# Layer 0's transposes through five PSUM banks, other step places in layers 0, 1 and 3, and layer 3's operand copies on VectorE

## The chip, the cores and the metric

The kernel runs on one NeuronCore of one Trainium2 chip, as one launch. The metric is the device time of that launch in microseconds. TensorE, VectorE, ScalarE and GpSimd are called PE, DVE, ACT and POOL, as in the profile; SP issues the DMAs. The eight batches are worked through in four pairs, one pair after the other, and the four pairs look alike in the trace.

## The reference, cut to what matters

Four graph attention layers act in turn on `x` (8 batches, 2048 nodes, 64 features) with one 0/1 adjacency `adj` (8 x 2048 x 2048). Each layer adds its input and normalizes.

```
x = LN(x + L0(x, adj)); x = LN(x + L1(x, adj)); x = LN(x + L2(x, adj)); x = LN(x + L3(x, adj))
L0: Wh = x W;  e_ij = leaky(src_i + dst_j, 0.2), masked; softmax over j; att Wh + x W_res; elu; LN with gamma, beta
L1: f = x W1 + b1; e_ij = leaky(f1_j + f2_i, 0.01), masked; softmax over i (columns); coefs f; elu
L2: 4 heads: s = leaky(q k^T / 8, 0.2), masked; softmax over j; mean over heads of prop v; leaky 0.2
L3: cos = beta (x x^T) / (|x_i| |x_j| + bias), masked; softmax over i (columns); P x
```

## The kernel before

Everything of a pair of batches lies in SBUF; the mask of a pair (2 x 2048 x 2048 bytes) is made once, in layer 0. In the code the layers are `NODES`, `LINE`, `ATTEND`, `COSINE`, here layers 0 to 3. A **stage** is one layer of one batch; `k % 8` numbers the stages of a pair: 0 and 1 are layer 0 for the first and the second batch, 2 and 3 layer 1, 4 and 5 layer 2, 6 and 7 layer 3. A stage walks over 16 tiles of 128 rows (layer 2: 64, four heads). The four engine programs are written out in the same loop order and meet only through semaphores, so each engine runs strictly in its own program order.

**Layers 0 and 2 (`Rows`).** For tile n ACT makes the leaky logits (layer 0: L865, 128x2048), DVE makes mask rows from the adjacency (L305, layer 0 only) and adds the mask with a running minimum (L978), ACT takes the exponential (L884), PE transposes the 128x2048 result in four chunks of 128x512 into PSUM (L771), DVE evacuates chunks 0 and 2 (L1000) and ACT chunks 1 and 3 (L896), and PE multiplies with the nodes (L785). The transposes of both layers go through a ring of three banks: the chunk that comes third after another waits until that one is evacuated.

**Layers 1 and 3 (`Columns`).** Step n has two PSUM items of 128x1024. PE puts the mask (L1119) and, in layer 3, the dot products (L1110) there; DVE combines them with ACT's row (L1270 in layer 1, L1288 in layer 3); ACT takes the exponential (L1211) with its row sum; DVE scales the values (L1257); PE multiplies (L1133). ACT also makes the next rows: one pass L1187 in layer 1, two passes (L1204 Ln, L1207 Exp) in layer 3.

**Side work.** Two kinds run beside a stage's loop. `FINISH_SLOTS[k % 8]` lists at which half-step (slot) of stage k each **finish step** of the stage before is issued (elu, residual, layernorm: DVE and ACT in turn, each waiting for the last, through `finished`). Layer 0's finish has 15 steps, f0 to f14: f0 L467 and L537, f1 L540, f2 L470, f3 L411 to L415, f4 L435, f5 L418 and L420, f6 L438 and L440, f7 L423 to L429, f8 L475 and L478, f9 L482, and f10 to f14 as f3 to f7. `UNIT_SLOTS[k % 8]` lists where the **operand units** of the next stage are issued: PE makes a 512-column block (L329 transposes of the nodes, L333, L339, L345, L349 or L354) and ACT or DVE evacuates it (L367 to L394). `UNITS_BY_ACT` says which units ACT evacuates. In layers 0, 1 and 3 a step has two slots, 2t at its start and 2t + 1 at its end; in layer 2 it has one. The diagonal matrix of the norms (L400, DVE) is made just ahead of unit 4 of layer 3, whose matmul (L354) reads it.

The PSUM places that matter: `PAIRS` are banks 0 to 3 (layer 1's and 3's items, layer 2's scores), `C0` banks 4 and 5 (layer 1's and 3's products), `SIDE` banks 6 and 7, layer 0's side units use banks 0 and 1.

Of the kernel before, what the change touches and what calls it, by code (L numbers as in the profile page):

```python
# [14 lines left out]
BANK = 512  # L15
# [12 lines left out]
def build(nc, x, adj, w0, w0_t, a0, gamma, beta, w1, w1_t, b1, a1, ba1, a2, ba2,  # L28
          wv, bv, wq_t, bq, wk_t, bk, cos_beta, cos_bias, out):
    B, N, D = x.shape  # L30
    T = N // P
# [7 lines left out]
    with ctx:  # L39
# [67 lines left out]

        ps = ctx.enter_context(nc.psum_tensor("ps", [P, 8 * BANK], F32))

        S0, T0, O0, C0 = 0, N, N + 3 * BANK, N  # L110
        PAIRS = (0, 2 * BANK)
        SIDE = (6 * BANK, 7 * BANK)
        TURN = 3

        landed = sem("landed")
        zeroed = sem("zeroed")
# [99 lines left out]
        def finished_before(k):  # L216
# [2 lines left out]

        FINISH_SLOTS = (  # L220
# [8 lines left out]
        )  # L229
        TURN_SLOTS = (1, None, None, 8, 4, None, None, 6)  # L230
        UNIT_SLOTS = (
# [8 lines left out]
        )  # L240
        UNITS_BY_ACT = ((0, 2, 4, 6), (0, 2, 4, 6), (), (), (0,), (), (0, 2, 4, 6), (0, 2, 4, 6))

        def finish_steps(k, h):
            return [f for f, slot in enumerate(FINISH_SLOTS[k % PAIR]) if k > 0 and slot == h]
# [1 line left out]
        def turn_here(k, h):  # L246
            return k > 0 and TURN_SLOTS[k % PAIR] == h
# [11 lines left out]
        def unit_by_act(k, u):  # L259

            layer = layer_of(k + 1)
            if layer in (NODES, LINE) and u >= 8 or layer == ATTEND and u >= 4:
                return False
            return u in UNITS_BY_ACT[k % PAIR]

# [368 lines left out]
        class Rows:  # L634
# [49 lines left out]
            def table(self):  # L684

                self.at, self.freed = {}, {}
                order = []
                for n in range(self.steps):
                    k, h = self.k0 + n // self.stage, n % self.stage
                    if self.heads:  # L690
                        if turn_here(k, h):
                            for bank in range(2):
                                order.append((("folded", k, bank), (finished, finished_before(k - 1) + 4 + bank)))
                        for j, u in units_at(k, h):
                            order.append((("side", k, u), out_by_unit[j, u]))
                    if self.quad_of(n) is not None:
                        for up in range(2):
                            order.append((("query", n // GROUP, up), (u_out, self.query_count(n // GROUP, up))))
                    for c in range(len(self.chunks)):
                        order.append((("turn", n, c), self.evacuated(n, c)))  # L700
                    if n >= FOLD and n % FOLD == 2:
                        order.append((("fold", n // FOLD - 1), (r_fold_out, self.g0 + n // FOLD)))
                    if n >= FOLD and n % FOLD == 3:
                        order.append((("back", n // FOLD - 1), (r_mixed, self.g0 + n // FOLD)))
                g = self.steps // FOLD - 1
                for key, at in ((("fold", g), SIDE[0]), (("back", g), SIDE[1])):
                    self.at[key], self.freed[key] = at, None
                for g, (key, reader) in enumerate(order):
                    self.at[key] = T0 + (g % TURN) * BANK
                    self.freed[key] = order[g - TURN][1] if g >= TURN else None  # L710

            def await_bank(self, pe, key):

# [348 lines left out]

        class Columns:

            def __init__(self, q, cosine):
                self.q, self.cosine = q, cosine
                self.k0 = q * PAIR + (6 if cosine else 2)
                self.steps = 2 * T
                self.n0 = q * (4 * T) + (2 * T if cosine else 0)
                self.i0 = q * (8 * T) + (4 * T if cosine else 0)  # L1070
                self.e0 = q * (8 * T) + (4 * T if cosine else 0)
                self.l0 = q * (2 * T)
                self.heads = False
                self.rows_before = (q + 1) * (2 * T * (1 + HEADS)) if cosine else q * (2 * T * (1 + HEADS)) + 2 * T
# [18 lines left out]
        def columns_tensor(pe, r):  # L1093
            cosine, n0 = r.cosine, r.n0
# [52 lines left out]
            def lead(n):  # L1147
                if n == 0:
                    if cosine:
                        pe.wait_ge(r_leaky, r.rows_before * 2)  # L1150
                    for u in (-2, -1):
                        pe.wait_ge(*out_by_unit[r.k0, units_before(r.k0) + u])
                    items(0)
# [192 lines left out]

        layers = []
        for q in range(B // 2):
            layers += [Rows(q, False), Columns(q, False), Rows(q, True), Columns(q, True)]

        def in_turn(eng, rows, columns):

# [98 lines left out]
```

## Time and profile before

| | us |
|---|---|
| three runs | 5539.22, 5542.12, 5545.42 (median 5542.12) |
| profiled execution | 5532.2, span on the core 5530.4 |
| busy in the span: PE, ACT, DVE | 5062.0 (92%), 4632.6 (84%), 4204.1 (76%) |
| layer 0 of the second pair, 1414.5 to 1629.5 | 215.0 |
| layer 1, 1629.5 to 1792.5 | 163.0 |
| layer 2, 1792.5 to 2584.8 | 792.3 |
| layer 3, 2584.8 to 2783.1 | 198.3 |

A layer's stretch is taken from ACT's first exponential of it to the first of the next layer. Busy time of an engine in such a stretch, and what ended its idle time, say which engine sets that layer's pace; an idle time of another engine costs nothing.

### The profile page before, as it was taken

The page shows a single profiled execution, that of the slowest core. Times are in us where ns is not written, and L with a number is a line of the kernel's source. Part 1 is how long each engine was busy: PE and PEld are TensorE (multiplying, and loading weights), DVE is VectorE, ACT ScalarE, POOL GpSimd, SP SyncE. Part 2 cuts the span into 40 slices and gives each one's busy share as a digit, 9 for nine tenths or more (in the row PEclk, how much of TensorE's full clock was granted, in tenths as well). Part 3 has the DMA queues.
Part 4 walks back from the last instruction along what each step waited for, and adds up shares of the span by engine and source line. Part 5 has one row for each costly group of instructions (what it writes and reads, how often), then busy time and mean ns, then how long its engine had stood idle before and what let it go on. Part 6 is the DMA issues. An engine that isn't in the chain of part 4 may idle for free. (4 is left out here: it accounts for less than half of the span.)

```text
span 5530.4 us, 89943 instructions
## 1 busy us (share of the span) xinstructions
PE 5062.0 (92%) x36012; PEld 2975.8 (54%) x36012; DVE 4204.1 (76%) x7013; ACT 4632.6 (84%) x4919; POOL 24.1 (0%) x16
## 2 busy tenths in 40 slices
PE   6789999998878999999877899999987789999997
PEld 5545666654544666665354466665535446656543
DVE  6887778776888877877588877787769887777765
ACT  6888888889887888888987888888898788888888
POOL 0000000000000000000000000000000000000000
PEclk9989999999999999999998999999999999999999
DMA  4300000000420000000051000000005100000000
GB/s 151 107 1 1 1 1 1 1 1 24 153 84 1 1 1 1 1 1 1 24 175 62 1 1 1 1 1 1 1 27 188 47 1 1 1 1 1 1 1 8
DMA packets 55390, 149.16 MB, mean 27 GB/s; under 512 B 38208, under 2 KB 38592, under 8 KB 38592
## 3 DMA queue, kind: packets, MB, share of 16 engines
q1 hardware_dynamic: 54976, 143.41, 7.6%
q8 instruction: 288, 4.72, 0.4%
q14 instruction: 126, 1.03, 0.1%
HBM read 139.20 MB, written 4.19 MB: 26 GB/s over the span
## 5 line engine op out<-in xcount | busy, mean ns | idle before, releaser
L1000 DVE COPY turned<-ps 128x512 f32<-128x512 f32 x1792 | 1139.7, 685 | 677.1 <-PE ps L771 675.0
L771 PE MATMUL ps<-ident,probs 128*128 128x128 f32 x10240 | 1315.9, 281 | 189.0 <-DVE turned L1000 91.0
L771 PEld LDWEIGHTS ps<-ident,probs 128*128 128x128 f32 x10240 | 1107.1, 141 | 687.3 <-issue 391.8
L875 ACT ACTIVATE probs<-ps,head_bias 128x1024 f32<-128x1024 f32 x1024 | 1138.0, 1112 | 332.0 <-PE ps L745 322.1
L884 ACT ACTIVATE probs<-probs,lowest 128x2048 f32<-128x2048 f32 x640 | 1284.1, 2006 | 4.3 <-DVE lowest L978 4.3
L785 PE MATMUL ps<-turned,nodes 128*64 128x256 f32 x10240 | 1261.2, 389 | 0.0
L745 PE MATMUL ps<-feat_t,query 64*128 64x512 f32 x4096 | 1027.5, 613 | 4.2 <-DVE lowest L1270 2.8
L785 PEld LDWEIGHTS ps<-turned,nodes 128*64 128x64 f32 x10240 | 687.7, 138 | 395.3 <-issue 118.9
L988 DVE CUSTOM_DVE_ANT_0 probs<-probs,mask,lowest 128x1024 f32<-128x1024 f32 x512 | 657.8, 1285 | 76.4 <-DVE lowest L988 3.0
L896 ACT ACTIVATE turned<-ps 128x512 f32<-128x512 f32 x768 | 452.7, 602 | 213.5 <-PE ps L771 213.4
L988 DVE CUSTOM_DVE_ANT_0 probs<-probs,mask 128x1024 f32<-128x1024 f32 x512 | 622.5, 1216 | 5.3 <-ACT probs L875 5.3
L745 PEld LDWEIGHTS ps<-feat_t,query 64*128 64x128 f32 x4096 | 372.3, 187 | 434.0 <-issue 412.8
L1133 PE MATMUL ps<-turned,v_norm 128*64 128x512 f32 x2048 | 531.5, 643 | 44.8 <-DVE v_norm L1257 31.8
L1211 ACT ACTIVATE turned<-turned,lowest 128x2048 f32<-128x2048 f32 x256 | 509.1, 1989 | 6.2 <-DVE lowest L1270 5.3
L1288 DVE CUSTOM_DVE_ANT_0 turned<-ps,probs 128x1024 f32<-128x1024 f32 x128 | 156.7, 1224 | 239.4 <-ACT probs L1207 166.3
L1187 ACT ACTIVATE turned<-query,row_bias 128x2048 f32<-128x2048 f32 x128 | 254.8, 1994 | 52.8 <-PE ps L1133 52.7
L978 DVE CUSTOM_DVE_ANT_0 probs<-probs,mask 128x2048 f32<-128x2048 f32 x128 | 292.6, 2286 | 4.9 <-ACT probs L865 3.5
L1204 ACT ACTIVATE probs<-query,cos_cols,norms 128x2048 f32<-128x2048 f32 x128 | 266.3, 2080 | 0.0
L1133 PEld LDWEIGHTS ps<-turned,v_norm 128*64 128x64 f32 x2048 | 131.6, 143 | 245.2 <-issue 183.2
L865 ACT ACTIVATE probs<-query,row_bias 128x2048 f32<-128x2048 f32 x128 | 256.7, 2009 | 4.0 <-DVE lowest L1288 2.2
L1207 ACT ACTIVATE probs<-probs 128x2048 f32<-128x2048 f32 x128 | 244.5, 1910 | 4.1
L1119 PE MATMUL ps<-ident_b,mask 128*128 128x128 fp8e5 x2048 | 159.3, 229 | 68.1 <-DVE lowest L1270 67.5
(145 smaller groups left out, 3877.2 us busy)
## 6 DMA issues: line engine op xcount, KB each, us to landing
adj_in<-in_adj SPq DMA_DIRECT2D x128, 1024.0 KB, 4.8
nodes<-in_x SPq DMA_DIRECT2D x8, 512.0 KB, 4.2
out<-tmp_a SPq DMA_DIRECT2D x8, 512.0 KB, 3.8
wv_sb<-in_wv SPq DMA_DIRECT2D x2, 64.0 KB, 2.2
probs<-in_wq_t SPq DMA_DIRECT2D x2, 64.0 KB, 2.5
probs<-in_wk_t SPq DMA_DIRECT2D x2, 64.0 KB, 2.4
probs<-in_bv SPq DMA_DIRECT2D x1, 128.0 KB, 3.0
w_sb<-in_w SPq DMA_DIRECT2D x2, 32.0 KB, 2.0
```

Of the source, the lines that this page charges most:

```text
L745: mm = pe.matmul(ps[:, S0 + col:S0 + col + BANK], query[rows, head % 2, t * P:(t + 1) * P], feat_t[rows, s, col:col + BANK], start=True, s ...
L771: mm = pe.transpose(ps[:, at + u * P:at + (u + 1) * P], probs[:, r.slot(n), j * P:(j + 1) * P], ident[:])
L785: mm = pe.matmul(ps[half:half + D, O0:O0 + 2 * P], nodes[:, s, j, :], turned[:, p % 2, j, :], start=(j < 2), stop=(j >= T - 2))
L875: act.activation(probs[:, r.slot(n), cols], ps[:, S0 + hf * HALF:S0 + (hf + 1) * HALF], ACT.Prelu, bias=head_bias[:, s, t, head:head + 1], ...
L884: act.activation(probs[:, r.slot(n), :], probs[:, r.slot(n), :], ACT.Exp, bias=lowest[:, n % SLOTS, 1:2], scale=-1.0, accum_out=denom[:, t ...
L896: act.activation(turned[:, p % 2, j0:j0 + size, (n % 2) * P:(n % 2 + 1) * P], ps[:, at:at + size * P].rearrange("p (a b) -> p a b", a=size ...
L978: dve.tensor_tensor_reduce(row, row, mask[:, s, t, :], GROW, HIGHEST, ALU.add, ALU.min, lowest[:, n % SLOTS, 1:2]).then_inc(r_masked, 2)
L988: dve.tensor_tensor_reduce(row, row, mask[:, s, t, hf * HALF:(hf + 1) * HALF], GROW, first, ALU.add, ALU.min, lowest[:, n % SLOTS, hf:hf + ...
L1000: dve.tensor_copy(turned[:, p % 2, j0:j0 + size, (n % 2) * P:(n % 2 + 1) * P], ps[:, at:at + size * P].rearrange("p (a b) -> p a b", a=siz ...
L1133: mm = pe.matmul(ps[up * D:(up + 1) * D, C0 + bank * BANK:C0 + (bank + 1) * BANK], v_norm[:, n % GROUP, :], probs_t[:, n % GROUP, q * BANK ...
L1204: act.activation(dst, query[:, s, :], ACT.Ln, bias=cos_cols[:, 1:2], scale=norms[:, s, t:t + 1]).then_inc(c_ln, 1)
L1211: act.activation(probs_t[:, n % GROUP, :], probs_t[:, n % GROUP, :], ACT.Exp, bias=lowest[:, n % 2, 2:3] if cosine else lowest[:, n % 2, 1:2],
```

## The change

The transposes of layer 0 rotate through banks 2 to 6 instead of 4 to 6 (layer 2 keeps three); since banks 2 and 3 are then also layer 1's, PE waits for the four evacuations of layer 0's last tile before it writes layer 1's first item. The slot tables are rewritten: the finish steps of stages 0, 1 (issued in stages 1, 2), 5 and 6 (issued in stages 6, 7), and the units in all stages but stage 5. ACT's share of the evacuations: layer 3's second batch (`k % 8` = 6) and the next pair's layer 0 (7) go to DVE altogether, also the kernel's first operands; unit 1 of layer 1's first batch and unit 7 of layer 3's first batch go to ACT, unit 0 of layer 2's second batch to DVE.

```diff
-        S0, T0, O0, C0 = 0, N, N + 3 * BANK, N
+        S0, O0, C0 = 0, N + 3 * BANK, N
-        TURN = 3
+        TURN_BANKS = {False: tuple(i * BANK for i in range(2, 7)), True: tuple(i * BANK for i in range(4, 7))}
...
         FINISH_SLOTS = (
...
-            (7, 8, 8, 9, 10, 11, 12, 13, 14, 15, 16, 17, 18, 19, 20),
-            (3, 4, 5, 6, 7, 8, 9, 10, 11, 12, 13, 14, 15, 15, 15),
+            (8, 9, 9, 10, 11, 12, 13, 14, 15, 16, 17, 19, 20, 21, 22),
+            (3, 3, 4, 4, 5, 6, 7, 8, 10, 12, 12, 14, 14, 15, 15),
...
-            (3, 4, 5, 6, 7, 8, 9),
-            (8, 9, 10, 11, 12, 13, 14),
+            (3, 4, 5, 8, 9, 9, 12),
+            (8, 9, 10, 11, 12, 13, 17),
...
         UNIT_SLOTS = (
...
-            (21, 21, 22, 22, 23, 23, 26, 26, 26, 26, 27, 27),
-            (17, 18, 19, 20, 21, 22, 23, 24, 25, 25, 26, 29),
-            (14, 15, 16, 17, 19, 20, 21, 22, 23),
+            (23, 23, 24, 24, 25, 25, 28, 28, 29, 29, 30, 30),
+            (17, 18, 19, 20, 22, 23, 24, 25, 26, 27, 29, 32),
+            (14, 15, 17, 18, 20, 21, 22, 23, 24),
...
-            (13, 14, 15, 16, 19, 20, 21, 22),
+            (11, 14, 15, 17, 19, 23, 26, 27),
...
-        UNITS_BY_ACT = ((0, 2, 4, 6), (0, 2, 4, 6), (), (), (0,), (), (0, 2, 4, 6), (0, 2, 4, 6))
+        UNITS_BY_ACT = ((0, 2, 4, 6), (0, 1, 2, 4, 6), (), (), (), (7,), (), ())
...
-                    self.at[key] = T0 + (g % TURN) * BANK
-                    self.freed[key] = order[g - TURN][1] if g >= TURN else None
+                    self.at[key] = TURN_BANKS[self.heads][g % len(TURN_BANKS[self.heads])]
+                    back = g - len(TURN_BANKS[self.heads])
+                    self.freed[key] = order[back][1] if back >= 0 else None
...
                 if n == 0:
                     if cosine:
                         pe.wait_ge(r_leaky, r.rows_before * 2)
+                    else:
+                        for c in range(4):
+                            pe.wait_ge(*r.rows.evacuated(2 * T - 1, c))
```

Below L706 the changed kernel's lines are one to seven higher than those of before (L771 is L772, L1211 is L1216).

On ACT, in the middle of layer 3's first batch, where the operands of the second batch are evacuated (L367 and L371 are those evacuations), there stood before:

```order
L1207 ACTIVATE probs<-probs 128x2048
L367 ACTIVATE probs<-ps,beta_scale 128x512
L371 ACTIVATE feat_t<-ps 128x512
L1211 ACTIVATE turned,denom<-turned,lowest 128x2048
L1204 ACTIVATE probs<-query,cos_cols,norms 128x2048
L1207 ACTIVATE probs<-probs 128x2048
L367 ACTIVATE probs<-ps,beta_scale 128x512
L371 ACTIVATE feat_t<-ps 128x512
L1211 ACTIVATE turned,denom<-turned,lowest 128x2048
```

and now, at the same steps:

```order
L1212 ACTIVATE probs<-probs 128x2048
L1216 ACTIVATE turned,denom<-turned,lowest 128x2048
L1209 ACTIVATE probs<-query,cos_cols,norms 128x2048
L1212 ACTIVATE probs<-probs 128x2048
L1216 ACTIVATE turned,denom<-turned,lowest 128x2048
```

Nothing but the three passes of each step is left on ACT there; the evacuations stand in DVE's order.

On DVE, in layer 1's first batch, at steps 6 to 8 of the loop, where the finish of layer 0's second batch ends its first normalization and starts the second (f8 to f10), there stood before:

```order
L475 TENSOR_TENSOR tmp_a<-tmp_a,gamma_row 128x1024
L478 TENSOR_TENSOR tmp_a<-tmp_a,beta_row 128x1024
L482 TENSOR_TENSOR tmp_a<-nodes,tmp_a 128x1024
L1270 ISA turned,lowest<-ps,turned 128x1024
L1270 ISA lowest 128x1
L1270 ISA turned,lowest<-ps,turned,lowest 128x1024
L1270 ISA lowest 128x1
L1252 RECIPROCAL inv<-denom 128x1
L1257 TENSOR_SCALAR v_norm<-mixed,inv 128x64
L411 TENSOR_REDUCE stat_a<-tmp_a 128x16
L413 TENSOR_SCALAR stat_a<-stat_a 128x16
L415 TENSOR_TENSOR tmp_a<-tmp_a,stat_a 128x1024
```

and now:

```order
L475 TENSOR_TENSOR tmp_a<-tmp_a,gamma_row 128x1024
L478 TENSOR_TENSOR tmp_a<-tmp_a,beta_row 128x1024
L1275 ISA turned,lowest<-ps,turned 128x1024
L1275 ISA lowest 128x1
L1275 ISA turned,lowest<-ps,turned,lowest 128x1024
L1275 ISA lowest 128x1
L1257 RECIPROCAL inv<-denom 128x1
L1262 TENSOR_SCALAR v_norm<-mixed,inv 128x64
L482 TENSOR_TENSOR tmp_a<-nodes,tmp_a 128x1024
L411 TENSOR_REDUCE stat_a<-tmp_a 128x16
L413 TENSOR_SCALAR stat_a<-stat_a 128x16
L415 TENSOR_TENSOR tmp_a<-tmp_a,stat_a 128x1024
```

The last step's mean and subtraction (f10) now come directly behind f9, ahead of the next step's items (L1270) and not behind them.

On PE, in layer 1's second batch, where the operands of layer 2 are made (L345 is unit 4, each L349 one of units 5 to 8), there stood before:

```order
L1133 MATMUL ps<-turned,v_norm 64x512 x4
L345 MATMUL ps<-wv_sb,feat_t 128x4 x16
L349 MATMUL ps<-feat_t,mix_sb 128x512
L1119 MATMUL ps<-ident_b,mask 128x128 x16
L1133 MATMUL ps<-turned,v_norm 64x512 x4
L349 MATMUL ps<-feat_t,mix_sb 128x512 x2
```

and now:

```order
L1135 MATMUL ps<-turned,v_norm 64x512 x4
L345 MATMUL ps<-wv_sb,feat_t 128x4 x16
L1121 MATMUL ps<-ident_b,mask 128x128 x16
L1135 MATMUL ps<-turned,v_norm 64x512 x4
L349 MATMUL ps<-feat_t,mix_sb 128x512 x2
```

Unit 5 no longer stands between unit 4 and the next step's mask and product.

## Rows read from the trace of the kernel before

**Rows 1.** Stretches of the second pair, layers 0 to 3: busy us by engine.

```profile
core 0: us, PE busy (x) PEld busy (x) DVE busy (x) ACT busy (x) POOL busy (x), PEclk, DMA share, GB/s
1414.50:1629.50 215.00, 166.71 (x1308) 115.92 (x1308) 188.49 (x235) 176.46 (x200) 0.00 (x0) 0.94 0.43 149
1629.50:1792.50 163.00, 132.65 (x978) 66.48 (x976) 131.41 (x259) 131.79 (x112) 0.00 (x0) 0.91 0.00 1
1792.50:2584.80 792.30, 785.79 (x5530) 479.44 (x5530) 605.61 (x990) 656.20 (x776) 2.90 (x1) 1.00 0.00 1
2584.80:2783.10 198.30, 176.36 (x1182) 78.63 (x1178) 124.90 (x269) 192.69 (x144) 2.90 (x1) 0.96 0.07 21
```

**Rows 2.** Waits in layer 0, second pair: total us, times, longest.

```profile
PE ps L771 <- DVE turned L1000: 25.0, 10, 5.8
...
DVE turned L1000 <- PE ps L771: 10.4, 30, 4.1
...
DVE feat_t L373 <- PE ps L329: 2.5, 2, 1.3
```

**Rows 3.** Timeline at layer 0's first tile: start, us, engine, line [idle before].

```profile
1423.06 1.28 DVE L1000 COPY turned<-ps 128x512 f32<-128x512 f32 x2
...
1424.95 0.60 ACT L896 ACTIVATE turned<-ps 128x512 f32<-128x512 f32 x1 [4.67 <-PE ps L771]
```

**Rows 4.** PE's timeline at layer 0's last tiles.

```profile
1613.15 2.00 PE L339 MATMUL ps<-w_sb,feat_t 64*128 64x65 f32 x16
1615.08 2.10 PE L771 MATMUL ps<-ident,probs 128*128 128x128 f32 x16
```

**Rows 5.** Timeline of ACT, then DVE, in layer 1's first batch.

```profile
1669.88 1.06 ACT L435 ACTIVATE tmp_b<-tmp_a 128x1024 f32<-128x1024 f32 x1 [7.60 <-DVE tmp_a L415]
...
1676.73 0.21 ACT L438 ACTIVATE stat_a<-stat_b 128x16 f32<-128x16 f32 x1 [1.93 <-DVE stat_b L420]
...
1674.84 0.16 DVE L1252 RECIPROCAL inv<-denom 128x1 f32<-128x1 f32 x1 [2.42 <-ACT turned L1211]
...
1677.23 0.17 DVE L423 SCALAR_TENSOR_TENSOR root<-stat_a 128x16 f32<-128x16 f32 x1 [0.53 <-ACT stat_a L440]
```

**Rows 6.** Waits in layer 1, second pair.

```profile
ACT turned L1187 <- PE ps L1133: 13.1, 7, 6.6
```

**Rows 7.** Timeline at the longest of them, layer 1's second batch.

```profile
1757.89 3.73 PE L345 MATMUL ps<-wv_sb,feat_t 64*128 64x4 f32 x32
...
1761.49 1.93 PE L349 MATMUL ps<-feat_t,mix_sb 64*128 64x512 f32 x2
...
1763.35 1.89 PE L1119 MATMUL ps<-ident_b,mask 128*128 128x128 fp8e5 x16
...
1765.17 3.55 PE L1133 MATMUL ps<-turned,v_norm 128*64 128x512 f32 x8
...
1768.77 2.00 ACT L1187 ACTIVATE turned<-query,row_bias 128x2048 f32<-128x2048 f32 x1 [6.63 <-PE ps L1133]
```

**Rows 8.** The same place as a stretch: busy us by engine, granted clock behind POOL.

```profile
1761.60:1768.40 6.80, 6.80 (x27) 2.64 (x26) 3.83 (x8) 0.54 (x2) 0.00 (x0) 0.50 0.00 0
```

**Rows 9.** ACT's groups in layer 3's first batch, 2584.8 to 2688.5: busy, mean ns | idle.

```profile
L367 ACT ACTIVATE probs<-ps,beta_scale 128x512 f32<-128x512 f32 x2 | 1.3, 670 | 0.0
L371 ACT ACTIVATE query<-ps 128x512 f32<-128x512 f32 x2 | 1.2, 597 | 2.8 <-PE ps L354 2.8
L371 ACT ACTIVATE feat_t<-ps 128x512 f32<-128x512 f32 x2 | 1.2, 587 | 0.0
```

**Rows 10.** ACT's timeline in layer 3's second batch, second pair, then fourth pair.

```profile
2737.63 2.00 ACT L1211 ACTIVATE turned<-turned,lowest 128x2048 f32<-128x2048 f32 x1
...
2744.02 1.99 ACT L1211 ACTIVATE turned<-turned,lowest 128x2048 f32<-128x2048 f32 x1
...
5477.03 1.99 ACT L1211 ACTIVATE turned<-turned,lowest 128x2048 f32<-128x2048 f32 x1
...
5482.94 1.99 ACT L1211 ACTIVATE turned<-turned,lowest 128x2048 f32<-128x2048 f32 x1
```

**Rows 11.** DVE's copies of the same shape, whole span.

```profile
L373 DVE COPY feat_t<-ps 128x512 f32<-128x512 f32 x92 | 62.7, 686 | 32.6 <-PE ps L329 32.6
```

More of the change, by code:

```diff
@@ L1063, in build, with __init__ @@
         class Columns:
-            def __init__(self, q, cosine):
-                self.q, self.cosine = q, cosine
+            def __init__(self, rows, cosine):
+                q = rows.q
+                self.rows, self.q, self.cosine = rows, q, cosine
                 self.k0 = q * PAIR + (6 if cosine else 2)
@@ L1348, in build @@
         for q in range(B // 2):
-            layers += [Rows(q, False), Columns(q, False), Rows(q, True), Columns(q, True)]
+            for heads in (False, True):
+                rows = Rows(q, heads)
+                layers += [rows, Columns(rows, heads)]
         def in_turn(eng, rows, columns):
```

6 rows, old and new, of the table UNIT_SLOTS are left out of this document.

## The prediction

> **What bounds the kernel now.** I read the stretches of one pair first, since the four pairs repeat; then, in each stretch, the waits and the timeline of the engine that is busiest there. No one engine sets the whole time [rows 1]. Layer 2 belongs to PE: 785.8 of 792.3 us busy, at full clock, so what moves on the other engines there is worth nothing. Layer 3 belongs to ACT: 192.7 of 198.3, while DVE is busy for 124.9. Layer 0 is a matter of DVE (188.5 of 215.0) with ACT close behind (176.5). In layer 1 nobody is full: PE 132.7, DVE 131.4, ACT 131.8 of 163.0, so some 31 us of a pair's layer 1 are waits of one engine for another. What can be won lies in layer 3's ACT work, in layer 1's waits, and in the 26.5 us that DVE is idle in layer 0.
>
> In layer 0 PE waits 25.0 us a pair for DVE's evacuations, and this is the wait that a longer ring of banks takes away. But DVE waits only 10.4 us for PE's transposes there [rows 2]: PE mostly stands still while DVE works without a pause.
>
> **Layer 3's evacuations.** In the first batch ACT makes six evacuations, 1.3 + 1.2 + 1.2 = 3.7 us, and stands idle 2.8 us for unit matmuls [rows 9]. How much of it the path pays is seen in the second batch, where one copy is added to a step: exponentials lie 2744.02 - 2737.63 = 6.39 us apart with it, and 5482.94 - 5477.03 = 5.91 in the fourth pair, which has no next pair to prepare [rows 10]. So a copy of 0.58 costs the path 0.48, and six cost 3.7 - 6 x 0.1 = 3.1. Of the idle 2.8 I give back half: the units behind the diagonal matrix now come singly, but PE still waits for DVE to make that matrix, and then the next step's items come late. That is 4.5 a pair, 18.0 in four (bounds 2.0 and 5.9 a pair). The second batch gives 4 x 0.48 = 1.9 in three pairs, 5.8 in all. On DVE the same copy takes 686 ns against 587 to 597 on ACT [rows 11, 9]; DVE has 198.3 - 124.9 = 73 us of idle time to hide it in [rows 1]. Were that cover gone, ten copies of 0.7 would cost 7 us a pair. The finish steps moved in this layer run under the same cover: DVE may wait for ACT's logarithm in the shared slot 9, up to two ACT passes, and has that much left in a step. The store of the finished nodes goes out later on SP's queue, well ahead of the next pair's loads.
>
> The Trainium skill (Advanced Engine Details and Errata, TRN2 Errata) speaks against this part: ScalarE sits closer to PSUM, and is to be used accordingly. The two rows agree, by 0.1 us a copy. By that rule the copies would stay on ACT, and the move would lose 10 x 0.1 x 4 = 4 us; by rows 10 it wins 24, because in this layer ACT's time is the path and DVE's is not.
>
> **Layer 1, first batch: the finish of layer 0.** Here ACT stands 7.60 us before f11, since f10 is issued behind the next items on DVE, and 1.93 before f13; DVE in turn stands 2.42 and 0.53 [rows 5]. In the new order f9 and f10 are one slot, ahead of the items, and f12 stands one slot ahead of f13. DVE carries this stretch, so what is safely won is its own idle time, 2.95; with ACT's second wait, which ends because f12 is early, it is 4.9. I take 4.5 a pair, 18 in all; bounds 1.5 (half of DVE's idle time comes back elsewhere: f2 and f3 now stand ahead of items too, and f2 has to wait for ACT's f1) and 9.5 (both of ACT's waits).
>
> **Layer 1, the units.** ACT waits 13.1 us a pair for PE's products, 6.6 of it once [rows 6]. That once is unit 4 (3.73) with unit 5 (1.93) right behind it, then mask and product [rows 7], at half clock [rows 8]. The new order puts unit 5 behind the product, so the product comes 1.9 us earlier: 7.7 in all, bounds 0 (PE pays it a step later) and 6.6. The other six waits, 6.5 together, come from slots with two units; most units now have a slot of their own. I take a third, 2.0 a pair, 8 in all; bounds 0 and 6.5. If PE pays for a unit in the wrong place, the next thing late is the product, then ACT's next row, which may run only three products ahead.
>
> **Layer 0.** At its first tile ACT stands 4.67 us because the fourth chunk's bank waits for DVE's copy at 1423.06, which lies behind mask work [rows 3]. With five banks that chunk is transposed at once. But the finish work that follows is DVE's, and ACT only arrives earlier where it waits for DVE again. What five banks can shorten is DVE's 10.4 for transposes, less its longest single wait of 4.1 at the layer's end, where nothing is left to do [rows 2]: 6.3 at most, and I take half, 3.2; with unit 1 on ACT (0.7 off the engine that is full) and a little lost at the end, 3.5 a pair, 14 in all. The end speaks against it: units 8 to 11 stood before the transposes of the last tiles but one, two groups of 2.00 [rows 4], and now the last two stand before the last tile's transposes and wait for DVE's copies of the two ahead. Bounds: minus 4.0 (both groups on the path, nothing won) and 10.4 + 2.5 = 12.9 (with the wait for units' transposes gone too).
>
> **The rest.** The added wait puts layer 1's first masks behind the last evacuations. What is behind it on PE is the last product; those who wait are DVE's first item and ACT. The masks take up to 1.89 [rows 7], and ACT's first row of layer 1 takes 2.00 after the same evacuation, so they are hidden: bounds 0 and 1.9, I take 0.3 a pair, 1.2 lost. Layer 2's changed units: PE's work is the same, so nothing; bounds plus and minus one copy, 0.7 a pair. The first operands: four copies 0.1 longer, once.
>
> **Sum.** 18.0 + 5.8 + 18 + 7.7 + 8 + 14 - 1.2 = 70 us. The profiled execution took 5532.2, 9.9 less than the median of the three runs; it would take 5462. Against the median, 5542.1 - 70 = 5472.
>
> **Rivals.** First, *the ring was the bound of layer 0*: the 25.0 us of PE's waits come back in each pair, 100 in place of 14, and the time is 5386. For it: these waits are PE's longest there. Against it: DVE cannot give more than its 26.5 idle [rows 1], and most of that ends for other reasons [rows 2]. The Trainium skill (Perfetto Trace Analysis, Identifying Performance Opportunities, Optimization Strategy) says that a gap which repeats can mean too few buffers in PSUM, on the engine that should be saturated; by the trace that engine is DVE, and the gap is PE's. Chance 0.06.
>
> Second, *only layer 3 pays*: in layers 0 and 1 the waits move with the steps, as DVE has the same work, and PE's units cost the same wherever they stand. Then 24 - 1 is won: 5519. For it: the three engines of layer 1 are equally busy, so each wait removed may show up at the next engine. Against it: DVE's and ACT's waits in rows 5 come from order alone. Chance 0.14.
>
> Third, on the other side, *PE falls to the lower clock in layer 1*. Behind the added wait PE stands idle at the layer's start, and singly placed units leave it short pauses. At 0.50 of the clock, 1.2 GHz, a step's mask and product take 1.89 + 3.55 = 5.44 [rows 7, 8], where ACT's two passes take 4.0: 1.44 lost a step. Sixteen steps more at that clock cost 23 a pair, 92 in all: 5472 + 92 = 5564. It decides from 70 / 4 / 1.44 = 12 more such steps a pair. For it: layer 1 has a mean clock of 0.91 [rows 1] and so some 29 us of low clock already. Against it: the work that PE gets per step is the same. Chance 0.05.
>
> Fourth, *the change doesn't do what it says*: finish work is DVE's in layer 0 and in layer 1, and at layer 0's end the units cost their full 4.0 a pair; with 24 won in layer 3 and 16 lost there, 5534. Chance 0.07.
>
> **How the numbers follow.** The forecast has 0.68; around it, with the terms' bounds taken as independent, some 36 us less is won or 51 more. The measurement tells about 0.2%, 11 us, from no change. Faster by more: forecast, first and second rival, 0.88; within it: the fourth, 0.07; slower: the third, 0.05. The range 5425 to 5515 holds the forecast's bounds to 8 in 10 and stops just short of the second rival; the first, third and fourth lie outside.
>
> **What would show it.** Layer 3's steps in the second batch are 5.9 us apart in all pairs, and its first batch is 4 to 5 us shorter; no L371 stands on ACT there. In layer 1, ACT's wait before f11 falls from 7.6 to about 2, and the 6.6 before the leaky row to under 5. In layer 0 PE's wait of 25.0 shrinks to a few us while the stretch loses no more than about 4. I am wrong if layer 0 shortens by more than 10 (the ring mattered), if layer 1 has more low clock than now, or if DVE's idle time in layer 1 is the same as before.

## The result, and the profile after

The changed kernel takes 5446.3 us (median of 4 runs, 5444.8 to 5447.5) against 5543.0 for the kernel before in the same session: a ratio of 0.9826, 95% interval 0.9809 to 0.9843, 97 us less. Forecast were 5472 and the range 5425 to 5515. The profiled execution after lies at its median (5446.7); that of before (5532.2) is 9.9 under its own and below each of the 66 other runs of that kernel (5534 to 5559), so the two spans differ by less: 5530.4 - 5444.9 = 85.5 us.

The stretches of the second pair after the change, layers 0 to 3, answer to [rows 1] (columns as there):

```profile
1391.50:1596.70 205.20, 161.73 (x1312) 117.70 (x1313) 185.54 (x234) 175.76 (x202) 0.00 (x0) 0.93 0.46 157
1596.70:1749.20 152.50, 127.19 (x976) 64.55 (x973) 130.20 (x259) 131.84 (x111) 0.00 (x0) 0.92 0.00 1
1749.20:2543.70 794.50, 788.33 (x5530) 480.82 (x5530) 605.68 (x990) 656.21 (x777) 2.91 (x1) 0.99 0.00 1
2543.70:2737.50 193.80, 175.60 (x1182) 80.20 (x1178) 131.12 (x279) 187.68 (x135) 2.90 (x1) 0.96 0.07 21
```

Read against [rows 1]: layer 0 is 9.8 us shorter, layer 1 10.5, layer 3 4.5, layer 2 2.2 longer. All four pairs together, by the same stretches: -38, -40, +9 and -17. ACT's busy time in layer 3 fell by 5.0 us and DVE's rose by 6.2: the ten copies, moved. In layers 0 and 1 the busy time of DVE and ACT hardly moved (DVE -3.0 and -1.2, ACT -0.7 and 0.0), so most of the 78 us there are waits of theirs that went. PE was busy 5.0 and 5.5 us less for the same work.

Waits in layer 0 of the second pair (total us, times, longest; PE's can be of a matmul or a weight load, the matmul's is shown), two of before that stand beside [rows 2], then those after the change:

```profile
ACT turned L896 <- PE ps L771: 22.0, 19, 4.7
PE ps L771 <- ACT probs L884: 18.2, 16, 2.8
```

```profile
PE ps L772 <- ACT probs L885: 35.5, 22, 11.6
ACT turned L897 <- PE ps L772: 13.1, 10, 4.3
...
DVE turned L1001 <- PE ps L772: 2.9, 13, 0.7
...
PE ps L772 <- DVE turned L1001: 1.9, 2, 1.5
```

PE's 25.0 us of waits for DVE's copies are 1.9, DVE's 10.4 for transposes are 2.9 and ACT's 22.0 are 13.1. Most of PE's standing moved: it now waits 35.5 us for ACT's exponentials instead of 18.2. ACT's timeline in layer 1's first batch, then its waits in the whole layer, against [rows 5, 6]:

```profile
1632.78 1.06 ACT L435 ACTIVATE tmp_b<-tmp_a 128x1024 f32<-128x1024 f32 x1 [2.20 <-DVE tmp_a L415]
...
1637.62 0.20 ACT L438 ACTIVATE stat_a<-stat_b 128x16 f32<-128x16 f32 x1
```

```profile
ACT turned L1192 <- PE ps L1135: 10.0, 7, 4.2
```

The wait before f11 fell from 7.60 to 2.20 us, that before f13 from 1.93 to nothing, and the longest wait for a product from 6.6 to 4.2.

### The profile page after: what moved, and what is told of

Read it like the earlier page. It is cut to its first block and busy times, and to the rows that moved or that the text cites. A ratio compares the mean times of both kernels' runs of the same rounds, so it can differ in the third digit from the quotient of the medians.

```text
span 5444.9 us, 89943 instructions
## 1 busy us (share of the span) xinstructions
PE 5033.7 (92%) x36012; PEld 2988.3 (55%) x36012; DVE 4214.2 (77%) x7049; ACT 4609.5 (85%) x4883; POOL 24.1 (0%) x16
## 5 line engine op out<-in xcount | busy, mean ns | idle before, releaser
L772 PEld LDWEIGHTS ps<-ident,probs 128*128 128x128 f32 x10240 | 1123.8, 143 | 647.8 <-issue 390.8
L772 PE MATMUL ps<-ident,probs 128*128 128x128 f32 x10240 | 1309.6, 282 | 162.5 <-ACT probs L885 145.2
L1216 ACT ACTIVATE turned<-turned,lowest 128x2048 f32<-128x2048 f32 x256 | 509.0, 1988 | 17.6 <-DVE lowest L1299 11.6
```

The lines of the kernel that those rows point to most:

```text
L772: mm = pe.transpose(ps[:, at + u * P:at + (u + 1) * P], probs[:, r.slot(n), j * P:(j + 1) * P], ident[:])
L1216: act.activation(probs_t[:, n % GROUP, :], probs_t[:, n % GROUP, :], ACT.Exp, bias=lowest[:, n % 2, 2:3] if cosine else lowest[:, n % 2, 1:2],
```

## Experiments

Each of the twelve kernels is compared with the kernel before on its own chip; "us" below is the difference of the two medians, and the 95% interval is that of the ratio. Of each kernel one execution was profiled; rows of stretches have the columns of [rows 1]. Where a layer of the second pair is cut further, seven steps means the stretch from the 21st to the 28th exponential of layer 0, where the finish work of the layer ahead is done; the end is what follows, up to layer 1.

### Layer 0: the ring and the tables

**Ring alone.** The kernel before, with only this and the added wait:

```diff
-        TURN = 3
+        TURN_BANKS = {False: tuple(i * BANK for i in range(2, 7)), True: tuple(i * BANK for i in range(4, 7))}
```

> The kernel before with five banks in layer 0 and the added wait, all tables as they were. Theory A (the ring gives DVE little, the tables give layer 0's gain): layer 0 of a pair shortens by 1 to 3 us, PE's 25.0 us of waits for DVE's evacuations fall below 10 all the same, and the time is 5531 to 5540. Theory B (the ring gives nearly all of layer 0's 9.9 us): layer 0 shortens by 7 to 10, the time is 5503 to 5515. Theory C (ring and tables need each other): under 2 us a pair here and under 2 with the tables alone.

Measured: 5544.1 against 5544.0, ratio 0.9997 (0.9987 to 1.0007): nothing. Its profile has layer 0 in 200.3, 216.2, 210.0 and 213.2 us, 10 less in all than in the profile of before: the seven steps are 3 to 4 us shorter, and the end is 2 to 5.5 longer (43.2 and 46.4 us in the first two pairs, 40.9 before). Layer 2, which the edit doesn't touch, is 18 us longer.

**Tables alone.** The kernel before, three banks:

```diff
-            (7, 8, 8, 9, 10, 11, 12, 13, 14, 15, 16, 17, 18, 19, 20),
+            (8, 9, 9, 10, 11, 12, 13, 14, 15, 16, 17, 19, 20, 21, 22),
...
-            (12, 13, 14, 15, 16, 17, 18, 22, 23, 24, 25, 26),
-            (21, 21, 22, 22, 23, 23, 26, 26, 26, 26, 27, 27),
+            (11, 12, 13, 14, 18, 19, 20, 24, 25, 29, 30, 31),
+            (23, 23, 24, 24, 25, 25, 28, 28, 29, 29, 30, 30),
...
-        UNITS_BY_ACT = ((0, 2, 4, 6), (0, 2, 4, 6), (), (), (0,), (), (0, 2, 4, 6), (0, 2, 4, 6))
+        UNITS_BY_ACT = ((0, 2, 4, 6), (0, 1, 2, 4, 6), (), (), (0,), (), (0, 2, 4, 6), (0, 2, 4, 6))
```

> The kernel before with layer 0's finish slots, operand slots and unit 1 on ACT as after the change; three banks, layers 1 to 3 as before. Theory A: layer 0 shortens by 6 to 9 us a pair, the time is 5507 to 5519. Theory B: by 0 to 2, 5535 to 5543. Theory C: by less than 2, or it grows by up to 4, since the units of the second batch then stand among the last tiles' transposes in a ring of three; 5538 to 5559.

Measured: 5534.1 against 5544.0, 0.9983 (0.9973 to 0.9992): 10 us less, in none of the three ranges and nearest to B's. In its profile too layer 0 is 10 us shorter in all (200.1, 214.4, 210.7 and 214.5) and layer 2 is 18 longer.

**The changed kernel with three banks.**

```diff
-        TURN_BANKS = {False: tuple(i * BANK for i in range(2, 7)), True: tuple(i * BANK for i in range(4, 7))}
+        TURN_BANKS = {False: tuple(i * BANK for i in range(4, 7)), True: tuple(i * BANK for i in range(4, 7))}
```

> The changed kernel with three banks again, everything else kept. Against the changed kernel's 5446, theory A: layer 0 is 1 to 3 us a pair longer, 5450 to 5458. Theory B: 7 to 10 longer, 5474 to 5486. Theory C: 8 to 14 longer, 5478 to 5502, and its layer 0 is no shorter than before the change. PE's waits for DVE's evacuations are back at some 20 us or more in layer 0 by all three.

Measured: 5480.1, 0.9885 (0.9870 to 0.9899), 34 us over the changed kernel. Its layer 0 takes 205.4, 215.0, 213.6 and 217.9 us in the four pairs: what it took before the change (204.7, 215.1, 215.0, 215.1).

**Ring and layer 0's tables together,** both diffs above on the kernel before:

> The kernel before with all of layer 0's part of the change (five banks, the added wait, the finish slots, the operand slots, unit 1 on ACT), and layers 1 to 3 as before. Theory C (ring and tables need each other: with the ring alone nothing was won, with the tables alone 10 us, and without the ring the changed kernel loses 34): together they win more than the two alone, 30 to 42 us, 5502 to 5514, with 7 to 10 us a pair off layer 0. Rival D (layer 0's gain also needs the new places in layers 1 and 3): under 20 us, 5524 or more.

Measured: 5504.7 against 5542.1, 0.9940 (0.9925 to 0.9955), 37 us, and layer 0 is 39 us shorter in the profile (195.4, 205.2, 205.1 and 205.1). By the medians theory C holds: nothing and 10 alone, 37 together. My own theory A gave the tables alone 24 to 36 and is wrong.

What each does, the seven steps show. Their waits in the second pair in the kernel before, then with the ring alone, the tables alone and the whole change:

```profile
ACT turned L896 <- PE ps L771: 6.3, 5, 2.8
...
ACT tmp_b L435 <- DVE tmp_a L415: 2.9, 1, 2.9
...
ACT stat_a L438 <- DVE stat_b L420: 0.9, 1, 0.9
```

```profile
ACT tmp_b L435 <- DVE tmp_a L415: 5.1, 2, 3.3
...
ACT probs L885 <- DVE lowest L979: 2.0, 2, 1.3
...
ACT stat_a L438 <- DVE stat_b L420: 0.9, 1, 0.9
```

```profile
ACT turned L896 <- PE ps L771: 9.8, 7, 3.4
```

```profile
ACT turned L897 <- PE ps L772: 2.6, 2, 1.4
...
ACT probs L885 <- DVE lowest L979: 1.8, 3, 1.1
...
ACT tmp_b L435 <- DVE tmp_a L415: 0.5, 1, 0.5
```

With the ring alone ACT no longer waits for transposes (6.3 to none), but it gets to its finish steps before DVE has done its part of them and waits for tmp_a and stat_b instead (2.9 + 0.9 before, 5.1 + 0.9 now). With the tables alone those waits are gone, and the ring of three makes ACT wait for transposes all the more (9.8). With both, most of either wait is gone. The stretch takes 53.7 us before, 50.7 with the ring, 51.9 with the tables, 47.3 with both.

That the two need each other doesn't follow. Over the four pairs the seven steps lose 15 us with the ring, 9 with the tables and 26 with both, so there they nearly add. Layer 0 of the third pair, before, with the ring, with the tables and with both; then of the second pair, with the ring and with the tables:

```profile
2783.14:2998.15 215.01, 166.78 (x1308) 115.90 (x1308) 188.52 (x235) 176.56 (x201) 0.00 (x0) 0.94 0.43 149
2790.97:3000.95 209.98, 161.83 (x1312) 118.54 (x1313) 187.38 (x235) 176.26 (x202) 0.00 (x0) 0.93 0.44 152
2783.53:2994.21 210.68, 165.04 (x1308) 115.00 (x1308) 187.44 (x234) 176.66 (x202) 0.00 (x0) 0.95 0.43 152
2773.90:2978.97 205.07, 163.25 (x1312) 120.11 (x1313) 185.46 (x234) 175.98 (x203) 0.00 (x0) 0.93 0.45 156
```

```profile
1414.58:1630.73 216.15, 167.40 (x1312) 121.80 (x1313) 187.58 (x235) 176.13 (x200) 0.00 (x0) 0.91 0.43 148
1413.86:1628.28 214.42, 171.62 (x1312) 120.03 (x1313) 187.44 (x234) 176.65 (x201) 0.00 (x0) 0.90 0.43 149
```

In the third pair the ring wins 5.0 us, the tables 4.3 and both 9.9; in the first 4.4, 4.6 and 9.3. There the two add, to within 0.6 us. Only in the second and fourth pairs does each alone win little or nothing (ring 1.1 longer and 1.9 shorter, tables 0.7 and 0.6 shorter), while both win 9.9 and 10.0. In those pairs TensorE had a lower granted clock in a part of the layer: with the ring alone 0.93 instead of 1.00 at the end, with the tables alone 0.87 and 0.92 instead of 0.94 up to the 21st exponential. So 18 of the 19 us that layer 0 gains beyond the sum of the two stand where the clock was lower; the rest of the medians' 27 isn't in layer 0: layer 2 is 18 us longer with either edit alone and 4 longer with both. Whether either edit alone brings the lower clock about, or only the executions that were profiled had it, isn't shown.

**Which of the tables.** The changed kernel with layer 0's finish slots as before:

```diff
-            (8, 9, 9, 10, 11, 12, 13, 14, 15, 16, 17, 19, 20, 21, 22),
+            (7, 8, 8, 9, 10, 11, 12, 13, 14, 15, 16, 17, 18, 19, 20),
```

> The changed kernel with layer 0's finish slots as before the change (each step one or two slots earlier), five banks and all the other new places kept. In layer 0's seven steps with the finish work the ring alone gave 3.1 us, the tables alone 2.0, both 6.5. Theory I (with five banks ACT reaches the finish steps sooner, and the later slots are what lets DVE's part of each be done by then): ACT's waits for DVE's finish work are back at 5 us or more in that stretch, it takes 50 to 51 instead of 47.3, and the time is 5455 to 5465. Rival (the operand slots made the difference): the stretch stays at 47 to 48 and the time at 5443 to 5450.

Measured: 5461.4, 0.9839 (0.9826 to 0.9853), 7 us over the changed kernel by the ratios and 15 by the medians, which are of different sessions; the seven steps take 50.7 in all four pairs. Their row and waits, as theory I had them:

```profile
1514.90:1565.60 50.70, 35.28 (x236) 24.97 (x234) 46.47 (x56) 40.59 (x48) 0.00 (x0) 0.83 0.38 129
```

```profile
ACT tmp_b L435 <- DVE tmp_a L415: 5.1, 2, 3.3
```

**Four banks.** `range(3, 7)` in the changed kernel.

> The changed kernel with four banks in layer 0 (3 to 6 in place of 2 to 6). With three banks it took 5480, with five 5446. Theory E (the point is that a tile's four chunks fit at once, so that PE never waits for the copy of the same tile): nearly all is kept, 5446 to 5456, and PE's waits for DVE's copies in layer 0 are under 8 us a pair. Rival F (PE must run ahead into the next tile, or past a unit): four banks give no more than half, 5463 to 5480.

Measured: 5463.9, 0.9857 (0.9839 to 0.9874): half of the ring's 34 us is lost, rival F. The place is the end, not the seven steps (47.3, as with five). Four banks, then five, at the end of the second pair's layer 0:

```profile
1561.60:1607.20 45.60, 40.02 (x346) 29.96 (x345) 32.61 (x50) 31.91 (x38) 0.00 (x0) 0.93 0.12 42
```

```profile
1555.70:1596.70 41.00, 36.16 (x342) 26.60 (x341) 32.07 (x50) 31.82 (x38) 0.00 (x0) 1.00 0.13 47
```

4.6 us more, and PE's busy time is 3.9 us longer for the same work, at a granted clock of 0.93 instead of 1.00. The operand units have banks of their own in layer 0. What shares the ring with the transposes is the product of the eight tiles before with the weights (L798) and its transposes back (L808). PE's timeline there with four banks, then with five:

```profile
1563.68 1.08 PE L798 MATMUL ps<-folded_in,w_sb 128*64 128x512 f32 x4 [2.06 <-DVE turned L1001]
1564.69 3.58 PE L772 MATMUL ps<-ident,probs 128*128 128x128 f32 x16
1569.99 0.63 PE L808 MATMUL ps<-ident,part 128*128 128x128 f32 x4 [1.72 <-DVE turned L1001]
```

```profile
1557.87 1.97 PE L772 MATMUL ps<-ident,probs 128*128 128x128 f32 x16 [1.80 <-ACT probs L885]
1559.68 0.60 PE L808 MATMUL ps<-ident,part 128*128 128x128 f32 x4
```

With four banks both wait for DVE's copies, 2.06 and 1.72 us (2.06 and 1.70 to 3.33 in the other pairs), and the sixteen transposes behind the first wait take 3.58 us instead of 1.97. With five banks neither waits. How much of the 4.6 is the waits and how much the clock behind them is not settled.

### Layer 1: finish slots and units

**Finish slots alone.**

```diff
-            (3, 4, 5, 6, 7, 8, 9, 10, 11, 12, 13, 14, 15, 15, 15),
+            (3, 3, 4, 4, 5, 6, 7, 8, 10, 12, 12, 14, 14, 15, 15),
```

> The kernel before with only layer 1's finish slots as after the change. Theory A (order alone makes the waits of DVE and ACT in that stretch): layer 1's first nine exponentials take 4 to 5 us less in a pair, the rest of the layer the same, 5523 to 5528. Rival (DVE is full there, and its waits move to the next step): under 1.5 us a pair, 5537 to 5543.

Measured: 5530.2 against 5544.0, 0.9975 (0.9965 to 0.9984), 14 us; the first nine steps take 48.6 us instead of 53.3 in the second pair. Theory A, at a little less than its price.

**Units alone.**

```diff
-            (17, 18, 19, 20, 21, 22, 23, 24, 25, 25, 26, 29),
-            (14, 15, 16, 17, 19, 20, 21, 22, 23),
+            (17, 18, 19, 20, 22, 23, 24, 25, 26, 27, 29, 32),
+            (14, 15, 17, 18, 20, 21, 22, 23, 24),
```

> The kernel before with only layer 1's operand slots as after the change. Theory A (ACT's waits for PE's products come from where the units stand): steps 9 to 32 of layer 1 take 4 to 6.5 us less in a pair, the first nine the same: 5518 to 5528. Rival (PE pays for each unit wherever it stands): under 1.5 us a pair, 5538 to 5544.

Measured: 5540.5 against 5542.1, 0.9999 (0.9990 to 1.0008): no difference, as the rival had it. But the rival's reason does not hold, for layer 1 itself is shorter: 156.8, 160.1, 160.3 and 160.0 us against 162.8, 163.0, 161.4 and 162.8. Layer 1 of the second pair and layer 2 of the third pair of this kernel, then layer 2 of the third pair before:

```profile
1628.20:1788.30 160.10, 132.22 (x978) 67.79 (x976) 130.97 (x259) 131.75 (x112) 0.00 (x0) 0.89 0.00 1
...
3157.30:3954.40 797.10, 790.60 (x5530) 481.91 (x5530) 605.50 (x990) 656.31 (x777) 2.90 (x1) 0.99 0.00 1
```

```profile
3159.60:3950.30 790.70, 784.19 (x5530) 478.54 (x5530) 605.61 (x990) 656.30 (x777) 2.90 (x1) 1.00 0.00 1
```

No edit touches layer 2 here. PE has the same 5530 matmuls and is busy 6.4 us longer in this pair, at a granted clock of 0.99 instead of 1.00. Over four pairs layer 2 is 17 us longer than in the profile of before, more than the 13 won in layer 1.

**Both together.**

> The kernel before with both of layer 1's parts: its finish slots and its operand slots. Alone the finish slots took 14 us off the median and the operand slots nothing that the runs can tell, although layer 1 itself got shorter by 3 to 4 us a pair in both profiles. Theory G (the two help each other inside layer 1): layer 1 takes 152 to 154 in every pair, 40 us less in all, and the time is 5500 to 5508. Theory H (they add, and what the operand slots won came back as lower granted clock in layers that no edit touched): layer 1 is 152 to 156, but the layers around it are longer than in the profile of before by more than 5 us in all, and the time is 5510 to 5530.

Measured: 5504.3 against 5545.3, 0.9924 (0.9910 to 0.9937): 41 us, where the two alone give 14 and 2. Layer 1 of this kernel in the second pair; then of the first pair before, with the finish slots, with the units and with both:

```profile
1619.90:1773.00 153.10, 126.70 (x978) 64.62 (x976) 130.44 (x259) 131.87 (x112) 0.00 (x0) 0.92 0.00 1
```

```profile
261.02:423.85 162.83, 133.87 (x978) 66.87 (x976) 131.41 (x259) 131.62 (x112) 0.00 (x0) 0.90 0.00 1
259.14:416.51 157.37, 128.44 (x978) 65.64 (x976) 130.96 (x259) 131.73 (x112) 0.00 (x0) 0.92 0.00 1
259.97:416.79 156.82, 128.70 (x978) 64.63 (x976) 130.36 (x259) 131.71 (x111) 0.00 (x0) 0.92 0.00 1
261.31:414.12 152.81, 126.71 (x978) 64.76 (x976) 130.51 (x259) 131.77 (x111) 0.00 (x0) 0.92 0.00 1
```

Theory G by the time: within the layer the four pairs lose 38 us, against 16 and 13 alone. But in the first pair, where all three have 0.92 of the clock, they lose 10.0 against 5.5 and 6.0, no more than the sum. The excess stands in the other pairs, where the finish slots alone have 0.90, the units alone 0.89 and both 0.92; in the second, PE is busy 5.5 us less than with the units alone, for the same 978 matmuls. So what the two seem to give each other goes with TensorE's clock, and that they help each other in any other way isn't shown. Part of theory H is true as well: layers 2 around it are 8 us longer than in the profile of before, with no edit in them. Of the 25 us that the medians show beyond the sum, 9 lie in layer 1.

### Layer 3

```diff
-            (3, 4, 5, 6, 7, 8, 9),
-            (8, 9, 10, 11, 12, 13, 14),
+            (3, 4, 5, 8, 9, 9, 12),
+            (8, 9, 10, 11, 12, 13, 17),
...
-            (13, 14, 15, 16, 19, 20, 21, 22),
-            (16, 17, 18, 19, 20, 21, 22, 23, 24, 28, 29, 30),
+            (11, 14, 15, 17, 19, 23, 26, 27),
+            (16, 17, 18, 19, 20, 21, 23, 24, 25, 28, 29, 30),
...
-        UNITS_BY_ACT = ((0, 2, 4, 6), (0, 2, 4, 6), (), (), (0,), (), (0, 2, 4, 6), (0, 2, 4, 6))
+        UNITS_BY_ACT = ((0, 2, 4, 6), (0, 2, 4, 6), (), (), (0,), (7,), (), ())
```

> The kernel before with only layer 3's part of the change: its finish slots, its operand slots and its copies on VectorE (the unit of the second batch of layer 2 among them). Theory A (ACT's time is the path): 4 to 5 us less in layer 3 of a pair, 5524 to 5530. Rival (only the second batch's four copies pay, the rest of the first batch waits for the diagonal matrix anyway): 1.9 a pair in three pairs, 5536 to 5540.

Measured: 5529.3 against 5542.1, 0.9977 (0.9968 to 0.9986), 13 us, and layer 3 is 3.5 to 5.7 us shorter in each pair, 19 in all. Theory A by both. What stayed is one step of the first batch. In the changed kernel, PE's timeline there, a stretch of it, and ACT's next row:

```profile
2605.87 2.05 PE L354 MATMUL ps<-adj_in,ones 128*128 128x512 f32 x2 [3.84 <-DVE adj_in L400]
2607.84 3.79 PE L1112 MATMUL ps<-feat_t,adj_in 64*128 64x512 f32 x8
...
2614.50 1.99 PE L1112 MATMUL ps<-feat_t,adj_in 64*128 64x512 f32 x8
```

```profile
2607.80:2611.60 3.80, 3.80 (x10) 1.23 (x10) 0.69 (x1) 3.77 (x4) 0.00 (x0) 0.50 0.00 0
```

```profile
2615.22 2.00 ACT L1216 ACTIVATE turned<-turned,lowest 128x2048 f32<-128x2048 f32 x1 [3.09 <-DVE lowest L1299]
```

PE waits 3.84 us for the diagonal matrix, and after that wait runs at 0.50 of the clock: the same eight matmuls take 3.79 and, seven us later, 1.99. ACT gets its row 3.09 us late. The same step takes 9.1 us from one exponential to the next in the second and fourth pairs and 7.9 in the first and third, where the second batch's last step is 1.1 longer instead.

### A version with less at layer 0's end

In the changed kernel the end of layer 0 still shows a wait. PE's timeline, then ACT's:

```profile
1579.58 3.67 PE L786 MATMUL ps<-turned,nodes 128*64 128x256 f32 x32
1583.18 3.78 PE L339 MATMUL ps<-w_sb,feat_t 64*128 64x65 f32 x32
1586.89 1.97 PE L772 MATMUL ps<-ident,probs 128*128 128x128 f32 x16
```

```profile
1588.02 0.60 ACT L897 ACTIVATE turned<-ps 128x512 f32<-128x512 f32 x1 [4.34 <-PE ps L772]
```

```diff
-            (23, 23, 24, 24, 25, 25, 28, 28, 29, 29, 30, 30),
+            (23, 23, 24, 24, 25, 25, 28, 28, 29, 30, 40, 48),
```

> The changed kernel with the last two operand units of layer 1's first batch (units 10 and 11) taken from the end of layer 0 into layer 1, at slots 40 and 48 (steps 4 and 8), where ACT needs them for tiles 8 and 12. At layer 0's end four such units take PE 3.7 us ahead of the last transposes. Theory A (PE is the path there, the units are hidden in layer 1): 1.85 us less a pair, 5436 to 5442. Rival (layer 1's steps pay for them, 0.9 us of PE and 0.65 of DVE each): 5443 to 5450.

Measured: 5444.8 (0.9818, 0.9803 to 0.9833): not told apart from the change. Layer 0 is 1.2 to 4.9 us shorter in a pair, the last tile by 1.8 as reckoned (3.4 in the third pair), and layer 1 is 1.1 to 2.9 longer, 7 in all; in the second pair's layer 1 PE is busy 4.1 us longer (131.3 against 127.2), at 0.90 of the clock. The rival, by the medians.

```diff
-            (23, 23, 24, 24, 25, 25, 28, 28, 29, 29, 30, 30),
+            (23, 23, 24, 24, 25, 25, 26, 26, 27, 28, 40, 48),
```

> As the run before it, and units 6 to 9 of that batch one or two slots earlier (26, 26, 27, 28 in place of 28, 28, 29, 30), so that no unit stands between the last product and the last transposes of layer 0. Theory A: up to another 1.85 us a pair, 5428 to 5440. Rival (the end of the finish stretch pays, as DVE and ACT copy these units there): no less than the run before it, 5440 to 5452.

Measured: 5466.3 (0.9856, 0.9839 to 0.9874), 20 us worse. The last tile is down to 12.8 us from 16.6, but the tile two before it is up to 8.9 from 5.5 (10.3 and 10.4 in the other pairs): units 6 and 7, now right behind units 4 and 5, make PE wait 0.77 us for ACT's copy and 1.40 for DVE's. Layer 1 loses 3 to 6 us a pair besides.

## Why the prediction was right, and where it was not

The direction and the range held, and the time was 26 us too high. By the three layers' own runs the change is 37 + 41 + 13 = 91 of the 97 us; forecast were 13 (layer 0 less the added wait), 34 and 24.

**Layer 0, the term that was mis-sized most.** It was put at 3.5 a pair; 8.3 to 10.0 came. Two steps failed. The first is "6.3 at most, and I take half", which measured the ring by DVE's waits for transposes. In the third pair, before and with the ring alone, ACT's and DVE's waits for transposes are:

```profile
ACT turned L896 <- PE ps L771: 22.0, 19, 4.7
...
DVE turned L1000 <- PE ps L771: 10.3, 30, 4.1
```

```profile
ACT turned L897 <- PE ps L772: 10.3, 15, 2.0
...
DVE turned L1001 <- PE ps L772: 8.8, 24, 3.9
```

The ring hardly touches DVE's waits and halves ACT's. That the 3.2 taken for it is not far from its 4.4 and 5.0 in the first and third pairs is luck. The second step is that the new places of the finish steps and the units were put at nothing in this layer, but for 0.7 for unit 1, and no reason was given: in the same pairs the tables alone win 4.6 and 4.3, and in the changed kernel the finish slots are worth 3.4 in the seven steps of every pair. I had read the finish work as DVE's, so that ACT could arrive early only to wait for DVE. That is just what the ring alone does, and the later slots turn this wait off. Half of the first rival's reasoning was right (the ring counts), but PE's 25.0 us were no measure of it: 23 of them went, and 10 came back as time. That PE's wait "shrinks to a few us" held, that "the stretch loses no more than about 4" fell, and the 10 beyond which I called myself wrong was reached in one pair and passed in none.

The page that the prediction names beside that rival, the Trainium skill (Perfetto Trace Analysis, Optimization Strategy), says that repeated gaps on the engine that should be saturated can mean too few buffers. The runs bear it out only in part: more banks alone read as 0 us by the medians and won 4.4 and 5.0 us in two of the four pairs.

**Layer 0's end** came out as reckoned, with nothing won: 40.9 us before and 41.0 after (42.6 in the third pair), units ahead of the last transposes, with the 16.6 us of the last tile against 11.8.

**Layer 1.** The finish step forecast 4.5 a pair and gave 4.7 in the first nine steps. The units forecast 3.9; in the profile of the whole change the rest of the layer lost 5.7 in the second pair (31.7 to 28.1 up to the 17th exponential, 37.0 to 37.3 up to the 25th, and 40.9 to 38.5 us). The mechanism is as put: the product ahead of unit 5 shortens ACT's longest wait from 6.6 to 4.2. What was not foreseen is that the medians show 14 and 2 us apart and 41 together; in the pair in which all had the same clock the two only add. The third rival, a lower clock in layer 1, didn't come about: the layer's mean is 0.92 after, 0.91 before. With the units alone it is 0.89 in three pairs. DVE's idle time in layer 1 fell from 31.6 to 22.3 us, as the prediction wants it.

**Layer 3.** The second batch is right to the step: its exponentials stand 5.92 us apart in the second pair too (2693.40 and 2699.32 on ACT's timeline; 6.39 before), and it lost 1.9 there. The first batch lost 2.6 instead of 4.5 (in the first and third pairs 3.7 and the second batch 0.8): of "the idle 2.8 I give back half" nothing came back in the second pair: ACT now stands 3.09 us ahead of the exponential instead of 2.8 ahead of the copies, since PE still waits for the diagonal matrix and then starts at half the clock. No L371 is left on ACT there.

**The added wait** was priced at 0.3. At the layer's start PE stood 0.99 us, its masks then took 1.05, and DVE's first item waited for ACT's row (2.26 us), which takes 1.99: hidden, and the first two steps take 4.4 and 8.2 us before and after. It was not run without the ring.

**Layer 2** was put at nothing. It is 9 us longer than in the profile of before, but kernels with an untouched layer 2 also show 4 to 18 us more than that profile (layer 0 whole 4, layer 1 whole 8, the units alone 17, the ring alone 18), and an untouched layer 0 shows 4 to 7 more (layer 1's three runs and layer 3's). So this says nothing against the moves in it; what they do by themselves was not run.

## What to carry to other kernels

A wait of one engine is worth what the next wait behind it leaves. Before a longer ring is written off because the engine it serves is not the bound, ask which work the freed engines reach earlier, and whether that work's order can be moved with it: here 23 us of PE's waits in a layer came back as 10. Try the edits of one stretch together as well as apart, for each alone may read as nothing: here the one read as 0 us, the other as 10, and both as 37. But before that is called a need of one for the other, compare the stretches in which the granted clock is alike: there the two won 4.4 to 5.0 and 4.3 to 4.6 us a pair, and both 9.3 to 9.9, which is their sum.

## What the runs showed of the hardware that was not expected

The same layer of the same program does not take the same time in each kernel or in each pair. Layer 2, with unchanged instructions, took 790.7 us at its shortest (the third pair of the kernel before, granted clock 1.00) and 797.1 at its longest (the row of the units alone, 0.99). Whether the edits in other layers change that, or only the executions that were profiled, isn't shown. The Trainium skill (TensorE: Matmul & The Clock Gate, Part 1: The HAM clock gate) says that the same kernel can run a different number of matmuls at the low clock from run to run, by a phase at its start. The rows fit that, with 6.4 us in 790 here, but no run here shows such a phase. In a kernel of four pairs this comes to some 18 us, as much as one of the edits, so the medians rank the parts, and a sum of two edits is judged where the clock is alike. Why the changed tables of layer 2's units show 794.0 to 794.5 in every pair of every kernel that has them, while the old ones go from 790.7 to 797.1, is open.
